# New task orders on all four engines, a new choice of which engine empties a bank, and nine more TensorE dummies

### What does this kernel compute?

```python
x = L0(x)  # adaLN; 16-head self-attention with rotary embedding and mask, cross-attention on 77 context tokens, gelu MLP 256-1024-256
x = L1(x)  # adaLN; self-attention in windows of 128 tokens, cross-attention over the 16 largest of 77 scores (top_k), swiglu MLP
x = L2(x)  # adaLN; self-attention over 256 tokens, cross-attention, gelu MLP

# the heart of each attention, and the top-k variant of layer 1
s = einsum('bqhd,bkhd->bhqk', q, k) * 16 ** -0.5
o = einsum('bhqk,bkhd->bqhd', softmax(s), v) @ w_out
top_s, top_i = top_k(s, 16)           # layer 1, cross
attn = softmax(top_s)

# layer 3: attention on the context, router, three experts, gate
nx = layer_norm(x, gamma, beta)
evidence = softmax(nx @ Wq @ (ctx @ Wk).T / 16) @ (ctx @ Wv)
combined = concat([nx, evidence, anchor])
routed = sum_e(router_probs[e] * (silu(combined @ e_w1[e] + e_b1[e]) @ e_w2[e] + e_b2[e]))
g = sigmoid(silu(combined @ gate_w1 + gate_b1) @ gate_w2 + gate_b2)
out = x + g * (routed @ out_w + out_b)
```

### What does the change do?

The strings that give the orders of TensorE (`P`), ScalarE (`A`), VectorE (`V`) and GpSimd (`G`) are replaced by others, 33 of the 104 letters of `C` change (ScalarE now empties 60 of these banks, where it emptied 57), and the stream of dummies grows from 2 to 11. No other task is added or dropped, and no instruction inside a task changes.

```diff
-WARM_N = 2
+WARM_N = 11
...
     "P": (
-        "6060011011b0000a602220002cc2112224111133611034333330155610000000111221166221104c303331005010011100001000012a112212140111"
-        "1b0e00c06001e3333005e1ee11221c1112e120430cce0030003031571011111110000111100a700b2002200221122421110433011133350033301500"
-        "01e011221221104110e33331005001011101001000001010100111111101110101"
+        "661001100ba100007762002c002222211112043143331116330336155001000011c072121112201460633331c0050100111000010000162a11221210"
+        "411110be700c0c0300333e1501eee117712212e12704011e30030003031571011110101100711110000bacc200220021122422111104330113333500"
+        "3301500001e2112122111104e03773300310501011101001000001010100111111101110101"
     ),
...
     "G": (
-        "0106101dd01c0d1100dd1100d881188090999101dd0011d0100110011"
+        "0160101d01dc0d01011dd00d01881188909991010d10011dd00110011"
     ),
     "C": (
-        "VAAVAVAVVVVAAVVAAAAAVVVAVAVVVVAVAVAVVAVAAAAAAAAAAAVAVAAAVAVAVVAAAVAVVVVVAVAAAAVVAVAVAVAAAAVVAAVAVVAAAAVV"
+        "AAVAVVAVVAAAAVAAAAAAVAVVVVAAVVVAAVAAVAAVAAAAAAAAAAVAVAAAVVAAVVAVAVAAAVVVAVAAVAAVAAVVVVVVVAVVAAAVAVAAAAVV"
     ),
```

More of the change, by code:

```diff
@@ L244 @@
     "P": (
-        "6060011011b0000a602220002cc2112224111133611034333330155610000000111221166221104c303331005010011100001000012a112212140111"
-        "1b0e00c06001e3333005e1ee11221c1112e120430cce0030003031571011111110000111100a700b2002200221122421110433011133350033301500"
-        "01e011221221104110e33331005001011101001000001010100111111101110101"
+        "661001100ba100007762002c002222211112043143331116330336155001000011c072121112201460633331c0050100111000010000162a11221210"
+        "411110be700c0c0300333e1501eee117712212e12704011e30030003031571011110101100711110000bacc200220021122422111104330113333500"
+        "3301500001e2112122111104e03773300310501011101001000001010100111111101110101"
     ),
     "A": (
-        "010100002200020112131113011331001100100112013c133310011101002002101110101e3333008ee0e1122108288210e139e00913100909301111"
-        "11000100000020021101113331113301000110120111133100011101000000011111110011"
+        "0010000200200221011133311113310000001022201111333310c0011010020022101010113333e1008e8ee11010222882e01193e009131009093011"
+        "11110011000000200112201131133110330100011012011113001001111000000011111110011"
     ),
     "V": (
-        "001660106100110b1000a062100020cc11c22111301611033310010610110000c221106621010010001111000000000011a1112210011100be010c16"
-        "0081811018081c9010900cc0119900031011110111110011101110000a2b00220021021211013001110300311001101e022021101100e33100111100"
-        "000010011110110011100111101"
+        "0160161101600010a10b0006001c00222011121130111631003601111000110cc201110c160060101111010000000001161a1120101001b0e011cc00"
+        "1818110180819010900011990003101111010011011110111000b0acc200200211220111013001103301100101e1202021101100e303131111000000"
+        "011001110110011100111101"
     ),
     "G": (
-        "0106101dd01c0d1100dd1100d881188090999101dd0011d0100110011"
+        "0160101d01dc0d01011dd00d01881188909991010d10011dd00110011"
     ),
     "C": (
-        "VAAVAVAVVVVAAVVAAAAAVVVAVAVVVVAVAVAVVAVAAAAAAAAAAAVAVAAAVAVAVVAAAVAVVVVVAVAAAAVVAVAVAVAAAAVVAAVAVVAAAAVV"
+        "AAVAVVAVVAAAAVAAAAAAVAVVVVAAVVVAAVAAVAAVAAAAAAAAAAVAVAAAVVAAVVAVAVAAAVVVAVAAVAAVAAVVVVVVVAVVAAAVAVAAAAVV"
     ),
```

### What did one profiled run look like?

One profiled execution on the slowest core, in us unless ns is written; L12 is line 12 of the kernel. 1 busy time (PEld: TensorE's weight loads), 2 busy tenths in 40 slices (PEclk: granted clock), 3 DMA queues, 4 the chain that ended last, 5 costly groups with the idle time before them and its releaser, 6 DMA issues.

```text
span 274.5 us, 6265 instructions; the slowest of 8 cores (270.0 to 274.5 us)
## 1 busy us (share of the span) xinstructions
PE 242.9 (88%) x2188; PEld 195.8 (71%) x2188; DVE 173.5 (63%) x675; ACT 157.4 (57%) x615; POOL 72.4 (26%) x111
## 2 busy tenths in 40 slices
PE   0799999699979898988988897999999989999994
PEld 0585767576968777554887796656777778999983
DVE  3389997787334768998796436598587342514135
ACT  4116975499326767678396032697888726444421
POOL 4161040103861209456313505600010120000000
PEclk9999999999999999998699999999999999999999
DMA  6999199966500799500080003980000000000001
GB/s 160 298 269 350 66 289 327 323 268 158 228 0 2 236 350 302 190 1 0 2 261 11 0 0 92 278 290 13 4 1 2 2 0 0 2 0 4 0 0 38
DMA packets 7014, 33.07 MB, mean 120 GB/s; under 512 B 1779, under 2 KB 2888, under 8 KB 5832
## 3 DMA queue, kind: packets, MB, share of 16 engines
q1 hardware_dynamic: 6840, 32.69, 37.8%
q10 hardware_dynamic: 144, 0.00, 0.0%
HBM read 32.41 MB, written 0.27 MB: 119 GB/s over the span
## 4 chain that ended last, share of the span: by engine, by line
PE 34%; issue 9%; DVE 4%; POOL 3%; ACT 3%; ACTq 0%; POOLq 0%; DVEq 0%
PE bank L718 20%; PE bank L862 5%; PE bank L1011 3%; PE bank L990 2%; ACT probs L1139 2%; PE bank L1037 1%; POOL left L693 1%; POOL probs L697 1%; POOL rstd L634 1%; PE bank L922 1%; DVE KM L1342 1%; DVE X L1236 0%; PE bank L809 0%; PE bank L835 0%; PE bank L965 0%
## 5 line engine op out<-in xcount | busy, mean ns | idle before, releaser
L1139 ACT ACTIVATE probs<-bank,nmax 128x77 f32<-128x77 f32 (+2 forms) x192 | 68.3, 406 | 10.7 <-DVE nmax L1428 4.8
L634 POOL TENSOR_TENSOR rstd<-ve,mhalf 128x1 f32<-128x1 f32 (+1 forms) x21 | 11.6, 552 | 125.0 <-DVE ve L1201 125.0
L718 PE MATMUL bank<-hT,w_odd 128*128 128x128 f32 x288 | 38.5, 277 | 2.3 <-ACT hid L1096 1.1
L1011 PE MATMUL bank<-ident,probs 128*128 128x128 f32 (+1 forms) x256 | 36.8, 281 | 3.5 <-ACT probs L1139 1.2
L1011 PEld LDWEIGHTS bank<-ident,probs 128*128 128x128 f32 (+1 forms) x256 | 28.2, 144 | 14.8 <-issue 7.1
L718 PE MATMUL bank<-hT,w_even 128*128 128x128 f32 x224 | 32.1, 301 | 6.7 <-ACT hT L1055 3.4
L718 PEld LDWEIGHTS bank<-hT,w_odd 128*128 128x128 f32 x288 | 35.0, 191 | 3.0 <-issue 2.0
L1139 ACT ACTIVATION_READ_ACCUMULATOR probs<-bank,nmax 128x1 f32 x160 | 36.9, 232 | 0.0
L718 PEld LDWEIGHTS bank<-hT,w_even 128*128 128x128 f32 x224 | 29.6, 211 | 9.4 <-ACT hT L1055 4.2
L1056 ACT ACTIVATE probsT<-bank 128x512 f32<-128x512 f32 (+1 forms) x36 | 20.9, 608 | 5.2 <-PE bank L1011 4.9
L1428 DVE TENSOR_REDUCE nmax<-bank 128x2 f32<-128x512 f32 (+2 forms) x32 | 19.0, 632 | 6.4 <-PE bank L995 3.4
(11 more groups left out here) (189 smaller groups left out, 458.1 us busy)
## 6 DMA issues: line engine op xcount, KB each, us to landing
w_even<-in_w SPq DMA_DIRECT2D x1, 4096.0 KB, 25.0
w_odd<-in_ada SPq DMA_DIRECT2D x2, 1536.0 KB, 16.3
w_odd<-in_w SPq DMA_DIRECT2D x1, 3072.0 KB, 13.0
w_odd<-in_w3a SPq DMA_DIRECT2D x2, 1536.0 KB, 11.8
w_even<-in_w SPq DMA_DIRECT2D x1, 2048.0 KB, 13.2
w_odd<-in_w SPq DMA_DIRECT2D x1, 2048.0 KB, 12.6
w_more<-in_ada SPq DMA_DIRECT2D x1, 1792.0 KB, 12.9
w_more<-in_w3b SPq DMA_DIRECT2D x1, 1792.0 KB, 8.4
```

The costliest lines, as they stand in the source:

```text
L634: nc.gpsimd.tensor_tensor(rstd[0:rows, k:k + 1], ve[0:rows, k:k + 1], mhalf[0:rows, :], ALU.pow).then_inc(rstd_ready, 1)
L718: last = nc.tensor.matmul(dst, x, y, start=(n == 0), stop=(n == len(pairs) - 1))
L1011: last = nc.tensor.transpose(b_[0:keys, x * P:(x + 1) * P], probs[:, probs_slot(s), x * keys:(x + 1) * keys], ident[:, :])
L1139: last = nc.scalar.activation(probs[:, probs_slot(t), at], score_bank(t)[:, at], ACT.Exp, bias=nmax[:, maxima_slot(t), x:x + 1], scale=1.0 ...
```

### How fast was the old version?

| | before |
|---|---|
| time, median of 3 runs | 277.34 us (277.25 to 278.51) |
| profiled execution: its time | 276.47 us |
| profiled execution: span of the slowest core (core 4) | 274.5 us |
| spans of the eight cores | 270.0 to 274.5 us |
| PE busy | 242.9 us (88%) |
| DVE / ACT / POOL busy | 173.5 / 157.4 / 72.4 us |
| DMA | 33.07 MB, mean 120 GB/s |
| PE's longest waits: first load of `w_more`; all those on `hT` of ACT | 6.9 us, 1 time; 3.8 us, 5 times |

### Faster or slower?

Slower: a run takes 1.0% more time than it did.

The changed kernel is slower: the ratio of its time to that of the kernel before is 1.0102, with a 95% interval of 1.0073 to 1.0131. Its six executions in that comparison took 278.0 to 281.4 us, 279.6 us in the mean. Over all 20 executions its median was 296.64 us, because in eleven of them two or four neighbouring cores ran at a mean granted clock between 0.84 and 0.92; these are left out of the comparison, and so are three of 283.5 to 285.4 us in which a single core fell to a mean clock of about 0.96, and two of 20 of the kernel before.

The account below looks back on a forecast made before the run. The prediction took TensorE to bound the kernel nearly everywhere, busy 242.9 of 274.5 us. It summed 277.3 - 2 (clock) - 2 (orders) + 1.5 (dummies) to 275.8, and predicted the likeliest case, 274.9 us, between 272.0 and 278.6.

Parts of the forecast that it names:

- The clock in layer 1's cross-attention: Layer 1's cross-attention: three new dummies likely keep TensorE's clock up, minus 3 us, with a chance of some two in three.
- That the slowest core would keep this gain: Whole kernel: the clock dip in layer 1's cross-attention is worth 3.4 us of the slowest core, which is the metric.
- Minus 2 us in the mean: Layer 1's cross-attention: minus 3 us from keeping the clock up, at some two in three, entered as minus 2.
- The new orders elsewhere: Outside that stretch: loads and emptying engines matched anew take perhaps 2 us of roughly 20 us of short waits.
- The cost of the dummies: On TensorE: nine added dummies hold it for 4.0 us; 1.5 us was set for those not wholly in waits.
- The sum: Whole kernel: 277.3 - 2 - 2 + 1.5, written as 275.8 us.
- the likeliest case: Whole kernel: the clock dip is gone on the slowest cores, and the time is 274.9 us.
- The strongest way to the other side: Whole kernel: new waits, clock dips elsewhere, dummies costing up to 4.0 us; about 279.5 us; slower by over 0.5% had 0.18.

### Why was the prediction wrong?

The forecast was 274.9 us, between 272.0 and 278.6, faster; measured was a ratio of 1.0102, about 279.6 us. The main cause of the loss is a pair of waits that the new orders open in the first 25 us of layer 0, and the fall of TensorE's clock behind them. With both waits taken out or cut to under 1 us, and dummies and all else left, the kernel came back from 1.0102 to 1.0031 of the time of the kernel before; with nothing but the masks made ahead of the rotation the kernel before went up to 1.0128.

**The clock in layer 1's cross-attention: right.** The prediction read a fall to half clock there, worth 3.4 us of the slowest core, and said that three dummies, one ahead of the transposes that wait, would likely prevent it. Afterwards the granted clock was 1.00 there on all eight cores. With nine dummies taken out it fell again on three of the eight, on one of them to 0.55 and 0.76, and the time rose to 283.8 us.

**That the slowest core would keep this gain: wrong.** "Minus 2 us in the mean" took the gain in one stretch for the gain of the kernel. The fall reappeared at 20 to 30 us, on six of eight cores in the profiled execution, where none had it before. On the worst of them the clock was at half for some 20 us, and its span was 283.3 us against 272.9 us on a core that kept its clock.

**The new orders elsewhere, "perhaps 2 us" of some 20 us of short waits: wrong, and this is the step that failed.** No row stood behind it, and two places of the new strings spoke against it. GpSimd's string begins `0160` in place of `0106`: the masks, which need a load, are made ahead of the rotation, which TensorE's first scores need. On a core where that load landed at 15.7 us TensorE waited 3.70 us for the rotated keys; on one where it landed at 12.2 us the wait was 0.37 us. And VectorE takes its first score reduction ahead of emptying a values bank, for which TensorE waits 1.2 us. Full-clock cores went from 271.2 to 273.6 us in the median, and to 272.4 us without nine dummies: the orders cost such a core about 1.2 us where 2 us of gain were forecast.

**The cost of the dummies, 1.5 us: right for a core at full clock.** Taking nine away saved such cores about 1.2 us. They are free only where the next task waits for something else than they do. The one ahead of the denominators' transposes is of that kind: TensorE waited 1.36 us there before, and after it the transposes followed with no wait. The two dummies of layer 0 are not. They wait for a bank that the next task would have to wait for without them (with the dummies gone that task waited 1.29 us for it), then take 1.16 us, and so come too late to fill the wait.

**The sum: a slip.** 277.3 - 2 - 2 + 1.5 is 274.8 and not 275.8, and with the 3 us of the likeliest case it is 273.8. The slip didn't decide the outcome: by either sum the kernel would be faster.

**The strongest way to the other side** was that the new orders open new waits, the clock dips elsewhere and the dummies cost up to 4 us, for 279.5 us. It came true in its first two parts. That its number fits the measured 279.6 us is luck: it names no cost for the waits, and the dummies cost a full-clock core 1.2 us and not 4. It gave VectorE's top-16 work as the reason for new dips, and they came at the start of layer 0, where there is none.

What stays open: the two waits together explain some two thirds of the loss, by the ratios 1.0102 and 1.0031, each with an interval of 0.003 to 0.004 on either side. With both gone, full-clock cores still need 273.0 us against 271.2 before; nine dummies account for about 1.2 us of that, and the rest wasn't separated. Neither wait taken away alone brought the time down: with only the masks loaded early the kernel took 1.0113 of the time before, with only the values' bank emptied early 1.0145. So the size of each by itself in the changed kernel isn't known; with either of them left, some cores still lost the clock.

### What carries over to other kernels?

With the slowest of eight cores as the metric, look at the worst landing of a load over all cores before a task that needs it is put ahead of one that doesn't: here that load let its task begin at 12.1 us on one core and at 15.7 us on another, and TensorE's wait behind it was 0.62 and 3.70 us. A dummy that takes the next task's bank fills no wait for that bank; put it where the next task waits for a semaphore of another kind, and read the clock over the whole kernel afterwards, since a fall that is gone in one stretch can come back in another. An engine's order is right only beside the orders of the others: putting one task back to its old place made this kernel slower, 1.0288, not faster.

### What did the runs show of the hardware?

The granted clock fell behind stretches with short waits and no long standstill. On core 4 of the changed kernel TensorE was busy for 2.87 of 5 us at 15 to 20 us, with one wait of 2.13 us, and the clock was at half from 20.6 us. The same waits did not always do the same: in the changed kernel with its masks loaded early, three waits of 0.35, 0.43 and 1.19 us came ahead of a fall on one core, while on another waits of 0.95, 0.43 and 1.19 us cost no clock. The changed kernel itself had cores at a mean clock of 0.988 and of 1.000 in one execution, with spans of 277.2 and 273.1 us, and its executions in the comparison lay 3.4 us apart.
